# A gated attention and feed-forward layer on one core: one adapter a batch by a table, and weights split during the projections

## The edit

Each batch gets one adapter, looked up in a table on the device. Its way-down weights (16 columns, twice) are loaded for each batch by an address read from the table, and the way down of both batches runs in four column quarters (batch and odd or even k). The way-up operand is one stack of 50 rows for each adapter: high, low, high, and the bias in high and low; four such stacks (none, and three) are made once, kept in DRAM, and loaded for each batch. The way up is then one matmul a block. The sums and the high and low parts of all seven weight operands are made during the projections, in 16 rounds, on ScalarE and VectorE, and stored in DRAM; at the change of stages both parts are loaded, and nothing is split there. Layer norm and transposes of the first pair come earlier, `split_u` comes first on VectorE in a pair, block 3 is finished before block 2, and the last output is stored in halves. All projection steps are unrolled.

```diff
-    body(Step(0))
-    with engine.Fori(0, BLOCKS_FROM - 1) as loop:
-        body(Step(1, loop))
-    for n in range(BLOCKS_FROM, QUADS - 1):
+    for n in range(QUADS - 1):
         body(Step(n))
...
     def load_blocks(r):
+        k, c = divmod(r, 4)
+        need(sp, g.wf_stored, 2 * r * DMA)
+        for o, (kb, nb) in WF_BLOCKS.items():
+            at = nb * HALF + c * P
+            sp.dma_start(m.w_seven[:, o, :], wf_v[:, 4 * kb + k, at:at + P]).then_inc(g.blocks_loaded, DMA)
+
+    def store_parts(r):
+        k, c = divmod(r, 4)
+        dst = [m.w_dram[t][:, :, k, c * P:(c + 1) * P] for t in range(2)]
+        sp.wait_ge(g.wf_lo, r + 1)
+        for t, part in enumerate((m.w_seven_hi, m.w_seven_lo)):
+            sp.dma_start(dst[t], part[:, :, :].bitcast(F32)).then_inc(g.wf_stored, DMA)
 
     def load_wf(o):
+        for t in range(2):
+            sp.dma_start(m.w_op[o][t][:, :, :].bitcast(F32), m.w_dram[t][:, o]).then_inc(g.wf_loaded[2 * o + t], DMA)
...
+    def load_la(i):
+        need(sp, g.u_done, i.n)
+        for b in range(2):
+            column = sp.value_load(m.adapter[0:1, 0, bass.ds(i.n * 2 + b, 1)], min_val=0, max_val=LR - RANK)
+            src = args["lora_a_t"][:, bass.ds(column, RANK)].rearrange("(k p) r -> p k r", p=P)
+            for n in range(2):
+                sp.dma_start(m.la[b][:, :, n * RANK:(n + 1) * RANK], src).then_inc(g.la_loaded, DMA)
+
+    def load_lb(i, b):
+        need(sp, g.f_done, i.n * 4 - 2 + 2 * b)
+        stack = sp.value_load(m.adapter[0:1, 1, bass.ds(i.n * 2 + b, 1)], min_val=0, max_val=ADAPTERS)
+        src = m.lb_dram[bass.ds(stack, 1), :, :].rearrange("a r n -> (a r) n")
+        sp.dma_start(m.lb[b][0:STACK, :].bitcast(F32), src).then_inc(g.lb_loaded[b], DMA)
...
     def feed_forward(i):                      # on the queue of SP
         for k in range(2):
             store_out(i + (-1), k)
-            load_x1(i + 1, k)
+            if not i.at(0):
+                load_lb(i, k)
+            if not (i.at(0) and k == 0):
+                load_x1(i + 1, k)
+        load_la(i + 1)
...
-    def lora_down(i, b):
+    def lora_down(i):
...
-        for k in range(KC):
-            row = LO_ROW * (k % 2)
-            mm = nc.tensor.matmul(m.u_ps[row:row + LR, b * P:(b + 1) * P], m.la[:, k, :], m.x2_full[b][:, k, :],
-                                  start=(k < 2), stop=(k >= KC - 2))
+        for k in range(0, KC, 2):
+            for q in range(4):
+                b, odd = divmod(q, 2)
+                mm = nc.tensor.matmul(m.u_ps[q * 2 * RANK:(q + 1) * 2 * RANK, b * P:(b + 1) * P], m.la[b][:, k + odd, :],
+                                      m.x2_full[b][:, k + odd, :], start=(k == 0), stop=(k == KC - 2))
         mm.then_inc(g.u_done, 1)
...
     def lora_up(i, q):
-        nc.tensor.matmul(ps[:, :], m.uT[b][:, :], m.lb_hi[:, cols], start=(q == 3), stop=False)
-        nc.tensor.matmul(ps[:, :], m.uT[b][:, :], m.lb_lo[:, cols], start=False,
-                         stop=True).then_inc(g.f_done, 1)
+        nc.tensor.matmul(ps[:, :], m.uT[b][:, :], m.lb[b][:, cols], start=(q == 3), stop=True).then_inc(g.f_done, 1)
...
+    def wf_sums(r):
+        dve.wait_ge(g.blocks_loaded, 4 * (r + 1) * DMA)
+        for n, (o, (a, b)) in enumerate(WF_SUMS.items()):
+            nc.vector.tensor_tensor(m.w_seven[:, o, :], m.w_seven[:, a, :], m.w_seven[:, b, :],
+                                    ALU.add if o == S2 else ALU.subtract).then_inc(g.wf_sum, 1)
+
+    def parts_low(r):
+        nc.vector.tensor_tensor(m.w_seven_lo[:, :, :], m.w_seven[:, :, :], m.w_seven_hi[:, :, :],
+                                ALU.subtract).then_inc(g.wf_lo, 1)
...
     def feed_forward(i):                      # on VectorE
         if i.at(0):
             a_low(i, A22)
-            for o in (S1, S2, S4):
-                sum_low(i, o)
-            split_wf(S4, 0)
-            dve.wait_ge(g.lb_hi, 1)
-            nc.vector.tensor_tensor(m.lb_lo[:, :], m.lb_raw[:, :], m.lb_hi[:, :], ALU.subtract).then_inc(g.lb_lo, 1)
-        sum_low(i, S3)
+            sum_low(i, S1)
+            attended(Step(BATCHES - 1), 1)
+        split_u(i, 0)
+        split_u(i, 1)
+        if i.at(0):
+            sum_low(i, S2)
+            sum_low(i, S4)
         row_stats2(i + 1, 0)
         before_norm(i + 1, 0)
-        split_u(i, 0)
-        split_u(i, 1)
+        sum_low(i, S3)
         norm(i + 1, 0)
...
+        outputs(i, 3)
         outputs(i, 2)
-        outputs(i, 3)
```

More of the change, by code:

```diff
@@ L28 @@
 LR = ADAPTERS * RANK
-LO_ROW = 64
-STACK = LO_ROW + LR
+BIAS_ROW = 3 * RANK
+STACK = BIAS_ROW + 2
+ADAPTER_STACKS = ADAPTERS + 1
 DMA = 16
@@ L35 @@
 QUADS = BATCHES // QUAD
[L37 removed]
+ROUNDS = 16
 GROUP_MM = KC * TERMS
@@ L340, in wo_piece, with wf_round @@
     return [t[:, k:k + 2, :] for t in m.wos[w // 4] + [m.wo_raw[w // 4]]]
[L345 to L363, removed]
+WF_BLOCKS = {A11: (0, 0), A12: (1, 0), S4: (1, 1), S1: (0, 1)}
+WF_SUMS = {S3: (S4, S1), S1: (S1, A11), S2: (S3, A11), A22: (A12, S2)}
+ROUNDS_LOADED, ROUNDS_MADE, ROUNDS_STORED = (3, 6, 9), (4, 7, 10), (5, 8, 11)
+def wf_round(i, s, slots):
+    if s in slots and 1 <= i.n:
+        r = 3 * (i.n - 1) + slots.index(s)
+        return r if r < ROUNDS else None
+    return None
 def nat_tile(tiles, i, b):
@@ L505, in projection @@
                 spread_moments(i + 1, b)
-        elif s == 11:
+        elif s == 10:
             for b in (2, 3):
                 store_moments(i + 1, b)
[L509 to L513, removed]
+        if (r := wf_round(i, s, ROUNDS_STORED)) is not None:
+            store_parts(r)
+        if (r := wf_round(i, s, ROUNDS_LOADED)) is not None:
+            load_blocks(r)
         if i.at(QUADS - 2) and s == 11:
-            for n in range(4):
-                sp.wait_ge(g.wf_sum_stored[n], 4 * DMA)
+            sp.wait_ge(g.wf_stored, 2 * ROUNDS * DMA)
             sp.wait_ge(g.stats_ready, BATCHES * 2)
@@ L583, in load_x1, with store_stacks @@
         sp.dma_start(m.x1[tile][:, :], src).then_inc(g.x1_loaded[tile], DMA)
+    def store_stacks():
+        sp.wait_ge(g.lb_hi, 1)
+        sp.wait_ge(g.lb_lo, 1)
+        for row, t in ((0, m.lb_hi), (RANK, m.lb_lo), (2 * RANK, m.lb_hi)):
+            for n in range(ADAPTERS):
+                sp.dma_start(m.lb_dram[1 + n, row:row + RANK, :],
+                             t[n * RANK:(n + 1) * RANK, :].bitcast(F32)).then_inc(g.lb_stored, DMA)
+        sp.dma_start(m.lb_dram[0, 0:BIAS_ROW, :], m.lb_hi[64:64 + BIAS_ROW, :].bitcast(F32)).then_inc(g.lb_stored, DMA)
+        for row, t in ((BIAS_ROW, m.lb_hi), (BIAS_ROW + 1, m.lb_lo)):
+            sp.dma_start(m.lb_dram[:, row, :], t[LR:LR + ADAPTER_STACKS, :].bitcast(F32)).then_inc(g.lb_stored, DMA)
+    def load_la(i):
+        if not i.within(PAIRS):
+            return
+        need(sp, g.u_done, i.n)
[5 more added lines that the diff above has]
+    def load_lb(i, b):
+        if not i.within(PAIRS):
+            return
+        need(sp, g.f_done, i.n * 4 - 2 + 2 * b)
+        stack = sp.value_load(m.adapter[0:1, 1, bass.ds(i.n * 2 + b, 1)], min_val=0, max_val=ADAPTERS)
+        src = m.lb_dram[bass.ds(stack, 1), :, :].rearrange("a r n -> (a r) n")
+        sp.dma_start(m.lb[b][0:STACK, :].bitcast(F32), src).then_inc(g.lb_loaded[b], DMA)
     def attention(a):
@@ L608, in attention @@
             load_values(a + 1)
-        if a.at(1):
-            sp.dma_start(m.la[:, :, :], args["lora_a_t"].rearrange("(k p) r -> p k r", p=P)).then_inc(g.la_loaded, DMA)
         if a.at(BATCHES - 2):
             sp.wait_ge(g.lb_zeroed, 1)
-            for rows, src in ((slice(0, LR), args["lora_b_t"]), (slice(LR, LR + 1), args["bias"].unsqueeze(0)),
-                              (slice(LO_ROW, STACK), args["lora_b_t"])):
-                sp.dma_start(m.lb_raw[rows, :], src).then_inc(g.lb_loaded, DMA)
+            for rows, src in ((slice(0, LR), args["lora_b_t"]),
+                              (slice(LR, LR + ADAPTER_STACKS), args["bias"].partition_broadcast(ADAPTER_STACKS))):
+                sp.dma_start(m.lb_raw[rows, :], src).then_inc(g.lb_in_loaded, DMA)
             load_wf(A11)
+            sp.wait_ge(g.mask_steps, MASK_STEPS)
+            load_la(Step(0))
         if a.at(BATCHES - 1):
+            load_x1(Step(0), 0)
+            load_x1(Step(0), 1)
             load_wf(A12)
-            load_x1(Step(0), 0)
             load_wf(S1)
-            load_x1(Step(0), 1)
+            store_stacks()
+            sp.wait_ge(g.scored, BATCHES * UNITS)
             load_wf(S4)
         if a.at(BATCHES):
+            load_x1(Step(1), 0)
+            sp.wait_ge(g.lb_zeroed, 3)
+            for b in range(2):
+                load_lb(Step(0), b)
             sp.wait_ge(g.o_done, BATCHES * 2 - 1)
@@ L636, in store_out @@
             return
+        if i.at(PAIRS - 1) and k == 1:
+            for n, h in enumerate((1, 0)):
+                sp.wait_ge(g.out_ready, PAIRS * 4 - 1 + n)
```

(85 more changed lines are left out.)

196 lines of the change are left out of this document (68 added, 128 removed).

## The program it belongs to

```python
x = x + tanh(g_xattn) * attention(layernorm(x), ctx)      # 32 batches of 128 rows, 1024 wide; 32 query heads, 8 key heads
# feed-forward with a low-rank adapter (LoRA), three adapters of rank 16:
def ffn(x, weight, bias, lora_A, lora_B, starts):
    y = einsum('bsd,od->bso', x, weight) + bias
    seg = searchsorted(starts, arange(B), side='right') - 1
    adapter = clip(seg - 1, 0, 2)                          # one adapter a batch
    lo = einsum('bsr,bor->bso', einsum('bsd,brd->bsr', x, lora_A[adapter]), lora_B[adapter])
    return y + where(seg > 0, lo, 0)
x = x + tanh(g_ffn) * ffn(layernorm(x), ...)
```

## The kernel as it stood

| | before |
|---|---|
| time, median of 3 runs (lowest, highest) | 1643.33 us (1642.75, 1645.78) |
| profiled execution: its own time, span | 1645.25 us, 1643.5 us |
| granted TensorE clock, mean | 0.995 |
| busy PE, DVE, ACT, POOL | 98%, 63%, 46%, 46% |
| projections, attention, feed-forward, roughly | 0 to 560, 560 to 1221, 1221 to 1643.5 us |
| DMA engines busy, 60 to 560 us and 1230 to 1600 us | 0.73, 0.22 |
| one pair, from way down to way down (1309.57 to 1335.07) | 25.50 us |
| starts of 512-column matmuls in a stream (1309.02 to 1309.25) | 0.23 us apart |
| load of all adapters' way-down weights, 192 KB in 1,024 rows | lands 12.6 us after its issue |

### Profiler output for the unedited kernel

One profiled execution on the slowest core, in us unless ns is written; L12 is line 12 of the kernel. 1 busy time (PEld: TensorE's weight loads), 2 busy tenths in 40 slices (PEclk: granted clock), 3 DMA queues, 4 the chain that ended last, 5 costly groups with the idle time before them and its releaser, 6 DMA issues.

```text
span 1643.5 us, 29335 instructions
## 1 busy us (share of the span) xinstructions
PE 1602.9 (98%) x9056; PEld 1294.8 (79%) x9056; DVE 1032.2 (63%) x1887; ACT 761.1 (46%) x2653; POOL 759.8 (46%) x600
## 2 busy tenths in 40 slices
PE   7999999999999999999999999999987999999998
PEld 6888888888888777777777777777766877878777
DVE  7544456556464466666666666666677676676674
ACT  5221212222224567777777777777762333333332
POOL 5302203113031455555555555555556657667675
PEclk9999999999999999999999999999989999999999
DMA  8876767868787655555555555555641222122121
GB/s 285 231 222 174 198 204 211 242 207 231 244 216 214 180 152 153 153 153 153 153 153 153 153 153 153 153 153 153 202 167 52 78 76 102 63 90 90 63 102 51
DMA packets 206549, 260.47 MB, mean 158 GB/s; under 512 B 18241, under 2 KB 159169, under 8 KB 206498
## 3 DMA queue, kind: packets, MB, share of 16 engines
q1 hardware_dynamic: 206498, 259.81, 55.1%
HBM read 175.85 MB, written 83.91 MB: 158 GB/s over the span
## 4 chain that ended last, share of the span: by engine, by line
PE 77%; DVE 7%; POOL 7%; issue 5%; DMA 1%; ACT 1%; POOLq 0%; SPq 0%; DVEq 0%; ACTq 0%
PE bank L706 31%; PE bank L765 21%; PE bank L730 7%; PE bank L844 7%; PE bank L719 6%; PE bank L746 4%; POOL x L1631 3%; POOL a_full L1617 3%; DVE a_op_lo L1402 2%; DVE stats L1369 1%; PE bank L801 1%; DVE parts L1411 1%; PE bank L860 1%; DMA bo_row<-in_bo 1%; DMA cT_raw<-in_ctx 1%
## 5 line engine op out<-in xcount | busy, mean ns | idle before, releaser
L979 ACT ACTIVATE probs<-bank,neg_max 128x128 f32<-128x128 f32 x1024 | 362.8, 366 | 183.2 <-DVE neg_max L1283 183.2
L1564 POOL TENSOR_TENSOR probs<-probs,inv_sum 128x512 f32<-128x512 f32 x256 | 266.7, 1042 | 375.6 <-DVE inv_sum L1289 375.6
L1280 DVE TENSOR_REDUCE row_max<-bank 128x4 f32<-128x512 f32 x256 | 175.9, 687 | 109.7 <-PE bank L719 109.7
L979 ACT ACTIVATION_READ_ACCUMULATOR probs<-bank,neg_max 128x1 f32 x1024 | 207.7, 203 | 0.0
L1631 POOL TENSOR_TENSOR x<-x,parts 128x512 f32<-128x512 f32 x128 | 176.5, 1400 | 58.1 <-ACT parts L1062 52.0
L706 PE MATMUL bank<-xT_hi,wq_hi 128*128 128x512 f32 x512 | 200.5, 392 | 2.1 <-DVE v_out L1167 2.1
L706 PE MATMUL bank<-xT_lo,wq_hi 128*128 128x512 f32 x512 | 199.4, 389 | 0.0
L706 PE MATMUL bank<-xT_hi,wq_lo 128*128 128x512 f32 x512 | 199.2, 389 | 0.0
L844 PE MATMUL bank<-w_op_hi,a_op_hi 128*128 128x512 f32 x448 | 180.5, 403 | 4.8 <-POOL w_op_lo L1537 3.7
L730 PEld LDWEIGHTS bank<-ident,probs 128*128 128x128 f32 x1024 | 120.3, 140 | 82.2 <-issue 33.4
L844 PE MATMUL bank<-w_op_lo,a_op_hi 128*128 128x512 f32 x448 | 175.6, 392 | 0.0
(11 more groups left out here) (120 smaller groups left out, 3446.9 us busy)
## 6 DMA issues: line engine op xcount, KB each, us to landing
q_stack<-queries SPq DMA_DIRECT2D x96, 512.0 KB, 6.7
cT_raw<-in_ctx SPq DMA_DIRECT2D x32, 512.0 KB, 6.6
x_nat<-in_x SPq DMA_DIRECT2D x32, 512.0 KB, 6.6
queries<-ring_hi SPq DMA_DIRECT2D x64, 256.0 KB, 2.7
queries<-ring_lo SPq DMA_DIRECT2D x64, 256.0 KB, 3.6
x_in<-in_x SPq DMA_DIRECT2D x32, 512.0 KB, 8.7
attended<-x_out SPq DMA_DIRECT2D x32, 512.0 KB, 7.9
x<-attended SPq DMA_DIRECT2D x32, 512.0 KB, 3.6
```

The source lines that it names most:

```text
L979: ins = nc.scalar.activation(m.probs[s % 4][:, j, :], m.score_ps[s % 2][:, j * P:(j + 1) * P], ACT.Exp, bias=m.neg_max[:, s, j:j + 1], sca ...
L1280: nc.vector.tensor_reduce(m.row_max[:, s, :], m.score_ps[s % 2][:, :].rearrange("p (g k) -> p g k", g=GROUPS), AX_X, ALU.max).then_inc(g.r ...
L1564: nc.gpsimd.tensor_tensor(m.probs[s % 4][:, :, :], m.probs[s % 4][:, :, :], m.inv_sum[:, s, :].unsqueeze(2).broadcast_to([P, GROUPS, P]), ...
```

## On the chip

Run time went up by 2.1%.

The kernel after takes 1677.38 us (median of 4 runs, 1676.93 to 1680.83) where the kernel before, on the same chip, takes 1644.55 us (4 runs): a ratio of 1.0207, 95% interval 1.0194 to 1.0221. It is 2% slower, 33 us, where 43 us less and 1600 us were predicted.

A forecast was written before the change was run, and what follows sets the result against it. The prediction took TensorE to bound the kernel where the change acts. Its terms, 15 + 11 + 9 + 11 + 1 - 4, gave 43 us less, so 1600 us, range 1586 to 1620.

The forecast's parts named there:

- TensorE bounds the feed-forward part, so what it no longer does comes off the time: Feed-forward part: TensorE has one wait of 0.35 us in a 25.5 us pair, so work removed from it shortens the time.
- the way up (15): Feed-forward pairs: eight way-up matmuls become four, about 0.23 us apart, over 16 pairs; 15 us less.
- the way down (11): Feed-forward pairs: column quarters bring the way down from 1.88 to 1.2 us, over 16 pairs; 11 us less.
- the wait before the way up (9): Before the first way-up matmul: about 0.55 us with restart goes, since VectorE makes that operand first; 9 us less.
- The projections: I charge 4 us: Projections: more DMA work in short packets and 16 rounds of sums and splits, with slack from four banks; 4 us more.
- The stage change: Stage change: TensorE's idle 7.72 and 3.14 us, with slow clock behind each; without the splits 11 us come back.
- The tail: End of the kernel: the halved last store returns about 1 us.
- The adapter loads: Feed-forward pairs: 4,096 short packets a pair need at most about 7 us of 24, hidden.
- the way named as the strongest to a slower kernel: Feed-forward pairs: four loads land one after another at 12.6 us each, 50 us a pair, about 2,010 us; slower 0.05.

## Afterwards

### Why the prediction was wrong

The change was forecast to take 43 us off and made the kernel 33 us slower. Two things made it slower. The main one is in the feed-forward part: the change keeps a small sum in SBUF, where GpSimd's work holds VectorE up on it, and with that sum in PSUM and nothing else changed the kernel took 1643.48 us instead of 1677.38. The other is in the projections: with the weight parts made there but not stored, it took 1656.26 us. No run has both. By stretches of the profiled executions, the fourteen pairs behind the first miss their forecast share (about 31 of the 35 us) by some 53 us, the projections theirs by 20.

**"TensorE bounds the feed-forward part, so what it no longer does comes off the time": wrong, and this is the step that failed.** TensorE was 98% busy and waited 0.35 us a pair, which reads like a bound. It was one of two loops of the same length. The other goes from a pair's second transposes (the turning of the normed rows of its second batch) through ScalarE's copies, GpSimd's sums and adds, VectorE's low parts, the split of the way-down result and the layer norm to the next pair's first transposes: 19.10 us before, and then 6.40 us of TensorE work to the second transposes, 25.50 us in all, the length of a pair. Nothing that the change takes from TensorE lies in those 6.40 us. With half of the way down and one of the two way-up matmuls left out of the kernel before, it took 1645.74 us, a ratio of 1.0003 (0.9993 to 1.0012): some 1.8 us less TensorE work in each of 16 pairs moved nothing. So the 35 us that the prediction booked for the way up (15), the way down (11) and the wait before the way up (9) were not to be had by taking work from TensorE. Nothing in the prediction followed the operand that comes from the other engines.

**The main cause in the pairs: the change makes that other loop longer.** The prediction had no term for this. The change puts the sum of the way-down rows in SBUF instead of PSUM. The two VectorE operations that read it are then held while GpSimd's adds run, up to 1.28 us instead of 0.28, and the split of the way-down result of both batches into high and low takes 4.4 us instead of 3.1. The next row is normed later, TensorE waits 2.2 us, and about every third pair the granted clock falls behind that wait (0.79 over the next 8 us, between its two levels of 1.2 and 2.4 GHz), another 1.6 us. The fourteen pairs behind the first take 22.7 us more. With the sum in PSUM and nothing else changed, the kernel took 1643.48 us instead of 1677.38, with pairs of 24.97 us. The Trainium skill says, in "SBUF — State Buffer", section "Who interferes with whom", that a VectorE cast can enter a mode that takes the ports it shares with GpSimd, that a `tensor_tensor` with both inputs in SBUF contends with GpSimd's reads, and that whichever comes second is blocked until the first one's whole instruction is over. The trace agrees: in the pair read, the three operations that are held end 0.08 to 0.12 us behind the end of a GpSimd add, where GpSimd is done they take 0.21 and 0.28 us from SBUF, and with the sum in PSUM they stay at 0.28 us.

**"VectorE now makes the way-up operand first, 9 us": the wait before the way up went, but the time did not.** The split stands ahead of the layer norm, in the loop that matters, in either order; early, both batches meet GpSimd at its adds. With VectorE's old order put back (the row statistics of the next pair first, then the split) and nothing else, the kernel took 1660.27 us, 17 us less: the second batch's two operations then come when GpSimd is done. These 17 us and the 34 us of the sum in PSUM shorten the same split, so they are not to be added up; no run has both.

**"The projections: I charge 4 us": the term was mis-sized, it is 24.4 us.** The mechanism named was more DMA work in short packets, and the four banks were taken to absorb it. They do not absorb a late operand. The moments and transposed rows of the next four batches are issued behind the stores of the weight parts and land later, VectorE waits for the moments 32.8 us instead of 1.9, and TensorE waits five times, 15.4 us in all. The rest is for the most part slow clock: 17 us at the lower level, 8.5 us lost by estimate, where before there was none. (One such stretch of 3.4 us, at 39.5 us, also came in a run of the kernel before with less TensorE work, so not every one is owed to the stores.) With the parts not stored the scores began at 500.3 us instead of 525.6, with all sums and splits still made, so the stores are the cause, with the waits of the queue for them to land, and the arithmetic is not. In the kernel with the sum in PSUM, issuing one of three stores behind the loads took off another 10 us, to 1633.60 us. In the kernel after, packets of 3,584 bytes instead of 512 took off 6 us, to 1671.04 us. How the remainder divides stays open.

**The stage change: the size came out, in part by luck.** It was put at 11 us, and it brought 6.8 us ahead of the first way down and 4.1 us in the first pair. The two waits that the prediction named went as it said: 7.72 us became 0.71 (it stood ahead of the last transposes and not behind them, as the prediction has it), and the 3.14 us before the first way up are gone. But the first pair has a new wait of 6.43 us, for a low part that VectorE takes from a bank, and it was made up for by waits of 1.92, 0.44 and 1.74 us for weight operands that went and that the prediction did not name, and by the shorter ways down and up.

**What held.** The way down in column quarters was put at 1.2 us and takes 1.01 us, though it was no gain; the matmul that the way up drops is gone. The tail gave 0.7 us for a forecast of 1. The adapter loads, 4,096 short packets a pair, landed a median of 2.4 and 3.1 us after their issue, and no TensorE wait is put down to them, so the way named as the strongest to a slower kernel did not happen; the slower kernel came by another.

### What to carry to other kernels

A busy share of 98% does not make an engine the bound. In a steady loop, follow the operand that crosses from one turn to the next, on all engines, add up its loop, and see which part of the work that you remove lies in it. Here the normed row was ready just as TensorE reached it, without a wait: that is what a second loop of the same length looks like. Keep small operands that VectorE reads next to a busy GpSimd in PSUM rather than in SBUF (34 us here), and put long stores behind the short loads that the next stage waits for (10 us here for one store in three).

### What the runs showed of the hardware that was not expected

- A VectorE cast of 32x128 and a subtraction of 16x128 took 0.28 us with the source in PSUM, in every one of 32 batches. With it in SBUF, beside GpSimd's adds, the cast took a median of 0.67 us and up to 1.16, the subtraction a median of 0.28 us and up to 1.28. From SBUF the same two took 0.21 and 0.28 us where GpSimd was idle.
- The fp32 way down, 4,096 columns in 32 instructions, took 1.01 us in column quarters (32 rows out of each) and 1.88 us in halves (48 rows), from its start to the start of the next matmul. The value sums, with as many columns in 8 instructions, take 1.00 us in quarters by the same measure (1140.91 to 1141.91 in the trace before), so the number of instructions did not matter here.
- Waits of 2.2 to 2.3 us on TensorE in each of 14 pairs were followed by the lower clock in four of them, which cost 1.6 us beside the wait. With waits of 0.4 to 0.6 us in their place (sum in PSUM) or 1.2 to 1.3 us (old order) no pair behind the first had it.
- 4,096 packets of 64 bytes a pair, in four loads issued within 3 us, landed a median of 2.4 to 3.1 us after the issue of their load.
